# The router's columns move into the gate product of the shared block, and the routing moves later

## Chip, cores and metric

One core of a Trainium2 chip runs the whole program. The metric is device time in microseconds of one execution, lower is better. Before the change it is 539.54 us (median of 3 runs, 538.26 to 539.56).

## What is computed

Two transformer-like layers on 2 x 2048 tokens of 128 features, float32: linear attention with 16 heads, a feed-forward product in int8, an LSTM-like recurrence over the tokens (with a LayerNorm in each cell), and a mixture of 8 experts of 176 units, of which each token uses two, plus a shared expert of 352 units. A LayerNorm with the residual follows each of the four. The part that the change touches, cut:

```python
def _L1_ffn_ref(x, Wg, W1, W2, W3, Ws1, Ws2, Ws3):
    xf = x.reshape(-1, c)
    router = xf @ Wg
    top_logits, idx = jax.lax.top_k(router, K)          # K = 2
    probs = jax.nn.softmax(top_logits.astype(jnp.float32), axis=-1)
    w = jnp.zeros((n, E), x.dtype).at[jnp.arange(n)[:, None], idx].add(probs)
    h = jax.nn.silu(jnp.einsum('tc,ech->eth', xf, W1)) * jnp.einsum('tc,ech->eth', xf, W2)
    y = jnp.einsum('eth,ehc,te->tc', h, W3, w)
    hs = jax.nn.silu(xf @ Ws1) * (xf @ Ws2)
    return y + hs @ Ws3
```

## The kernel before

The tokens are cut into 8 tiles of 512 (NT = 8). A first stage (to about 190 us) does the attention of all tiles. A ramp follows, and then a loop with one body per tile (`moe_tile`), in which three tiles are in work at once. The body of tile t multiplies tile t through the experts, makes the last steps of the recurrence of tile t+1 and its routing (`emit`), and the first steps of the recurrence of tile t+2 (`recur`).

**Blocks.** The 1408 routed and 352 shared hidden units make 14 blocks of up to 128 (NJ = 14): 11 routed ones, in which 16 units of each of the 8 experts lie together, and 3 shared ones (SHARED = 3), the last of 96 units (LASTK). The shared ones come first in a tile, since they need no routing weights: `block_of(j)` gives shared block j for j < 3. So the 96-unit block is j = 2. Each block has, on PE, a gate product and an up product (`up`), and a down product that adds into the output bank (`down`); on ACT the silu (`block_silu`) and the rounded part hid_hi (`block_high`); on DVE the product of the two (`block_product`: for routed blocks first `gu`, which takes the routing weights `w_bc`, then `hid`); on POOL the rest, hid_lo (`block_low`). Every float32 product is made of three matmuls in fp32r: high by high, low by high, high by low (`product3`).

**The order of work is written out by hand.** Every engine has its own program that walks the same steps: in pass j of a body, steps 2j and 2j+1 of `recur`, `quantise` and `emit`, and between them the block work, gate and up three blocks ahead (AHEAD = 3) and down for block j. So in pass 11 PE begins block 0 of the next tile, and block 3, the first routed one, in pass 0 of the next body. An engine does its instructions in the order of its queue, so a wait in front holds all that stand behind it. Semaphores tie the engines together.

**The routing of tile t+1 in the body of tile t** (line numbers of the profile): PE makes the logits in pass 9 (`emit` step 18.5, L1959 and L1961), four times a product of 128 tokens with 16 columns (high and low part of the router weights, `w_router_2`) and one with 8 columns. DVE routes in three parts (`route`): part 0 at step 19 (sum of the logits L1483, maxima, `above`, `arg`), part 1 at step 22 (`in_order` to `chosen`), part 2 at step 23 (`w2x`, `w_units` L1512). Between parts 0 and 2 ACT makes `tanh_arg` (step 21, L704). PE turns `w_units` at step 25 in pass 12 (L1648), and ACT copies the result to `w_bc` (step 26, L709). The first `gu` of block 3 needs it.

**Others around it.** The cell state of tile t+2 comes out of a scan (L1386) at step 21; PE turns it at step 24, DVE takes its statistics (L1294, L1298) at step 24, POOL makes rstd and shift (`norm_std`, L980 to L988) at step 25, ACT the normed `c_norm` (L601) at step 0 of the next body, and PE's int8 product of the tile after it (L1859, step 2 in pass 1) waits for it, because both use bank 6. ACT copies the finished sums to yT (L737) at the start of a body and does the output norms (`x`, L601) in passes 10 and 11.

## Time and profile before

| | |
|---|---|
| time, median of 3 runs | 539.54 us (538.26 to 539.56) |
| profiled execution | 539.21 us, span 537.4 us |
| PE (TensorE matmul) busy | 489.7 us, 91% of the span, 4283 instructions |
| DVE (VectorE) busy | 402.4 us, 75% |
| ACT (ScalarE) busy | 325.3 us, 61% |
| POOL (GpSimd) busy | 303.0 us, 56% |
| granted TensorE clock, mean | 0.990 of full speed |

The span is the time from the first to the last instruction; the execution's own time is some 2 us longer. A matmul's end is modelled, and matmuls overlap: of two that follow each other the starts are the measure, not the durations. In the timelines an entry "xN" is N equal instructions merged, and a bracket gives the idle time of the engine just before and who ended it.

### The profile page before, as it was taken

How to read it: one execution, taken by the hardware profiler on the slowest of the kernel's cores; microseconds unless marked ns; L12 is line 12 of the kernel's file. 1: busy time of each engine (PE TensorE's matmuls, PEld its weight loads, DVE VectorE, ACT ScalarE, POOL GpSimd, SP SyncE). 2: the span in 40 equal slices, each digit the busy share in tenths (PEclk: the TensorE clock that was granted, in tenths of full speed). 3: DMA queues.
4: the chain of work that ended last, by engine and by line, in shares of the span. 5: the costliest groups of instructions: out<-in, count | busy, mean ns of one | idle time of the engine just before them, and what ended most of it. 6: DMA issues, size and time to landing. Idle time of an engine off the chain costs nothing. (4 is left out here: it accounts for less than half of the span.)

```text
span 537.4 us, 12660 instructions
## 1 busy us (share of the span) xinstructions
PE 489.7 (91%) x4283; PEld 393.2 (73%) x4283; DVE 402.4 (75%) x1110; ACT 325.3 (61%) x718; POOL 303.0 (56%) x411
## 2 busy tenths in 40 slices
PE   5899999999999687889999999999999999999994
PEld 3788888888887565667777777777677777777783
DVE  4386596696686867776787887887887886888685
ACT  3654765755753326458657657757657757656653
POOL 8443463463563214176576576676676676657563
PEclk9999999999999889999999999999999999999998
DMA  5610000000000000000000000000000000000001
GB/s 140 151 43 1 22 23 3 23 22 3 2 3 3 1 1 2 1 1 0 2 0 2 20 1 1 21 1 2 20 2 1 21 0 2 21 1 1 21 0 40
DMA packets 15077, 8.36 MB, mean 16 GB/s; under 512 B 1603, under 2 KB 15014, under 8 KB 15014
## 3 DMA queue, kind: packets, MB, share of 16 engines
q1 hardware_dynamic: 15014, 7.56, 5.2%
q8 instruction: 34, 0.56, 0.4%
q14 instruction: 29, 0.24, 0.2%
HBM read 5.46 MB, written 2.10 MB: 14 GB/s over the span
## 5 line engine op out<-in xcount | busy, mean ns | idle before, releaser
L1026 POOL TENSOR_TENSOR hid_lo<-hid,hid_hi 128x512 fp32r<-128x512 f32 (+1 forms) x111 | 143.6, 1295 | 96.9 <-ACT hid_hi L732 93.4
L1530 DVE TENSOR_TENSOR gu<-bank0to,w_bc 128x512 f32<-128x512 f32 x88 | 60.6, 689 | 31.6 <-PE bank0to L1656 29.8
L1652 PE MATMUL bank0to<-x3T_hi,w_hi 128*128 128x512 f32 (+1 forms) x192 | 78.5, 409 | 0.0
L1656 PE MATMUL bank0to<-x3T_lo,w_hi 128*128 128x512 f32 (+1 forms) x192 | 75.9, 395 | 0.1
L1653 PE MATMUL bank0to<-x3T_hi,w_lo 128*128 128x512 f32 (+1 forms) x192 | 75.7, 394 | 0.0
L732 ACT ACTIVATE hid_hi<-hid 128x512 fp32r<-128x512 f32 (+1 forms) x112 | 69.9, 624 | 7.3 <-DVE hid L1538 6.0
L1135 DVE TENSOR_TENSOR scores<-bank0to,causal_half 128x768 f32<-128x768 f32 x32 | 30.6, 956 | 45.4 <-PE bank0to L1723 45.3
L1534 DVE TENSOR_TENSOR hid<-gu,bank0to 128x512 f32<-128x512 f32 x64 | 44.0, 687 | 20.0 <-ACT bank0to L721 18.3
L721 ACT ACTIVATE bank0to<-bank0to 128x512 f32<-128x512 f32 x64 | 37.6, 587 | 29.5 <-PE bank0to L1656 29.4
L1652 PE MATMUL bank<-hid_hi,w_hi 128*128 128x512 f32 (+1 forms) x112 | 44.8, 400 | 0.0
L1656 PE MATMUL bank<-hid_lo,w_hi 128*128 128x512 f32 (+1 forms) x112 | 44.4, 397 | 0.1
L1653 PE MATMUL bank<-hid_hi,w_lo 128*128 128x512 f32 (+1 forms) x112 | 44.3, 395 | 0.0
L1656 PEld LDWEIGHTS bank0to<-x3T_lo,w_hi 128*128 128x128 f32 (+1 forms) x192 | 35.8, 186 | 9.3 <-DVE x3T_lo L1460 0.5
L529 ACT ACTIVATE v_own<-v_tok 32x128 f32<-32x128 f32 x128 | 40.5, 316 | 3.0
L1652 PEld LDWEIGHTS bank0to<-x3T_hi,w_hi 128*128 128x128 f32 (+1 forms) x192 | 35.9, 187 | 7.4 <-ACT x3T_hi L700 0.2
L1653 PEld LDWEIGHTS bank0to<-x3T_hi,w_lo 128*128 128x128 f32 (+1 forms) x192 | 36.0, 187 | 7.3
L1723 PE MATMUL bank0to<-qT,k_heads 32*128 32x64 f32 (+1 forms) x1024 | 36.2, 277 | 0.0
L1723 PEld LDWEIGHTS bank0to<-qT,k_heads 32*128 32x128 f32 x1024 | 32.6, 190 | 4.4 <-issue 1.3
L985 POOL TENSOR_TENSOR rstd<-var_eps,minus_half 128x4 f32<-128x4 f32 x27 | 29.5, 1094 | 4.0
L1765 PE MATMUL bank<-scores,v_own 128*36 128x64 f32 (+1 forms) x1024 | 30.0, 213 | 0.0
L1765 PEld LDWEIGHTS bank<-scores,v_own 128*36 128x36 f32 x1024 | 26.5, 117 | 4.7 <-issue 0.3
L888 POOL TENSOR_SCALAR k_heads<-kT,in_quad 128x512 f32<-128x512 f32 x30 | 20.6, 702 | 12.8 <-DVE kT L1114 12.8
(257 smaller groups left out, 1167.5 us busy)
## 6 DMA issues: line engine op xcount, KB each, us to landing
x_cur<-in_L_attn_x_dram SPq DMA_DIRECT2D x8, 256.0 KB, 2.8
out_dram<-x SPq DMA_DIRECT2D x7, 256.0 KB, 2.3
w_ff<-in_L_ffn_W_dram SPq DMA_DIRECT2D x2, 704.0 KB, 5.8
w_ff<-in_L_ffn_W_dram SPq DMA_DIRECT2D x8, 88.0 KB, 3.8
w_ff<-in_L_ffn_Ws_dram SPq DMA_DIRECT2D x2, 176.0 KB, 6.6
w_nat<-in_L_attn_W_dram SPq DMA_DIRECT2D x1, 256.0 KB, 3.4
out_dram<-x SPq DMA_DIRECT2D x2, 128.0 KB, 1.8
w_raw<-in_L_ffn_weight_int_dram SPq DMA_DIRECT2D x1, 128.0 KB, 3.6
```

The lines of the kernel that those rows point to most:

```text
L529: nc.scalar.activation(v_own[p][32 * r:32 * r + 32, :, QUADS * b:QUADS * (b + 1), r, 0:D], v_tok[p][32 * b:32 * b + 32, :, r::4, 0:D], ACT ...
L721: nc.scalar.activation(ps_g[j % 3][:], ps_g[j % 3][:], ACT.Silu).then_inc(s["silu_ready"], 1)
L732: nc.scalar.activation(hid_hi[b][0:m], hid[b][0:m], ACT.Copy).then_inc(s["hi_ready"], 1)
L1026: nc.gpsimd.tensor_tensor(hid_lo[b][0:m], hid[b][0:m], hid_hi[b][0:m].bitcast(F32), ALU.subtract)\
L1135: nc.vector.tensor_tensor(scores[:], ps_scores, causal_half[:].unsqueeze(1).to_broadcast([P, QUADS, SCORES]), ALU.mult).then_inc(s["masked ...
L1530: nc.vector.tensor_tensor(gu[j % 2][:], ps_u[j % 2][:], w_bc[p][:], ALU.mult)\
L1534: nc.vector.tensor_tensor(hid[b][:], gu[j % 2][:], ps_g[j % 3][:], ALU.mult)\
L1652: nc.tensor.matmul(o, w1, x_hi, start=first, stop=False)
L1653: nc.tensor.matmul(o, w0, x_hi, start=False, stop=False)
L1656: return nc.tensor.matmul(o, w1, x_lo, start=False, stop=last)
L1723: ins = nc.tensor.matmul(ps_scores[:, g, at:at + span], k_heads[p][rows, 4 * n + b, :, :].rearrange("p r j -> p (r j)"), qT[p][rows, end - ...
L1765: ins = nc.tensor.matmul(ps_numT[rows, end - size:end], v_own[p][:, n, QUADS * b + g, :, :].rearrange("p r d -> p (r d)"), scores[:, g, at ...
```

## The change

The 8 columns of the router weights are placed in the weight buffer `w_ff` right behind the shared gate columns, so they are split into high and low with the rest, and the gate product of the 96-unit block makes 104 rows: 96 gate rows and, in partitions 96 to 103, the logits. That block is now j = 0 of a tile. ACT copies the 8 rows of logits from the bank to `logits_T` ahead of the silu of that block, PE turns them with four transposes at step 23 (behind the down product of pass 11), and DVE routes at steps 24, 25 and 26 instead of 19, 22 and 23. ACT's `tanh_arg` moves from step 21 to 25, PE's turn of `w_units` from 25 to 27, ACT's `w_bc` from 26 to 27, behind the silu and the high part of pass 13. The separate router weights, their two operations on POOL and the eight small matmuls of each tile go. In the ramp the same steps are written out in a new order.

```diff
-    W_COLS = 2 * HALL + NJ * P
+    W_COLS = 2 * HALL + EXPERTS + NJ * P
...
+        logits_T = sb("logits_T", [LASTK + EXPERTS, TILE])
...
             up_first()
-            second(20, 21, 22)
-            out(18.5, 19)
+            second(20)
+            logits_out()
+            second(21, 22)
+            out(23, 24)
             begin(0)
-            out(21, 22, 23)
+            out(25, 26)
             begin(1)
             second(24, 25)
             begin(2)
-            out(25, 26)
+            out(27)
...
-            return NJR + j if j < SHARED else j - SHARED
+            return NJR + (j + SHARED - 1) % SHARED if j < SHARED else j - SHARED
...
-            sp.dma_start(w_router[:], Wrouter).then_inc(s["wl_router"], 16)
+            sp.dma_start(w_ff[:, REST + HSH:REST + HSH + EXPERTS], Wrouter).then_inc(s["wl_ff"], 16)
...
-                elif step == 21:
+                elif step == 25:
                     act.wait_ge(s["arg_ready"], t + 1)
...
-                elif step == 26:
+                elif step == 27:
                     act.wait_ge(s["wT_ps"], t + 1)
...
+            def logits_out(t):
+                act.wait_ge(s["g_ps"], NJ * t + 1)
+                act.wait_ge(s["logit_ps"], t)
+                nc.scalar.activation(logits_T[LASTK:LASTK + EXPERTS], ps_g[0][LASTK:LASTK + EXPERTS], ACT.Copy)\
+                  .then_inc(s["logitT_ready"], 1)
+
             def block_silu(t, p, j):
 
                 n = NJ * t + j
                 m = units(j)
+                if j == 0 and t:
+                    logits_out(t)
...
-            pool.wait_ge(s["wl_router"], 16)
-            nc.gpsimd.tensor_copy(w_router_2[:, 0, :], w_router[:]).then_inc(s["router_hi"], 1)
-            pool.wait_ge(s["router_hi"], 1)
-            nc.gpsimd.tensor_tensor(w_router_2[:, 1, :], w_router[:], w_router_2[:, 0, :].bitcast(F32), ALU.subtract)\
-              .then_inc(s["router_ready"], 1)
...
-                elif step in (19, 22, 23):
-                    route(t, (19, 22, 23).index(step))
+                elif step in (24, 25, 26):
+                    route(t, (24, 25, 26).index(step))
...
-                    step(nc.vector.tensor_reduce(logits[:], ps_b[:, 0:SUB * 2 * EXPERTS]
-                                                 .rearrange("p (s a e) -> p s e a", s=SUB, a=2), AX.X, ALU.add))
+                    step(nc.vector.tensor_copy(logits[:].rearrange("p s e -> p (s e)"), ps_b[:, 0:SUB * EXPERTS]))
...
-                elif step == 18.5:
-                    pe.wait_ge(s["x3hi_ready"], t + 1)
-                    pe.wait_ge(s["x3lo_ready"], t + 1)
-                    pe.wait_ge(s["router_ready"], 1)
+                elif step == 23:
+                    pe.wait_ge(s["logitT_ready"], t + 1)
+                    experts = slice(LASTK, LASTK + EXPERTS)
                     for n in range(SUB):
-                        o = 2 * EXPERTS * n
-                        tok = slice(P * n, P * n + P)
-                        nc.tensor.matmul(ps_b[:, o:o + 2 * EXPERTS], x3T_hi[p][:, tok],
-                                         w_router_2[:].rearrange("p a e -> p (a e)"), start=True, stop=False)
-                        ins = nc.tensor.matmul(ps_b[:, o:o + EXPERTS], x3T_lo[p][:, tok], w_router_2[:, 0, :],
-                                               start=False, stop=True)
+                        ins = nc.tensor.transpose(ps_b[:, EXPERTS * n:EXPERTS * (n + 1)],
+                                                  logits_T[experts, P * n:P * n + P], ident[experts, experts])
                     ins.then_inc(s["logit_ps"], 1)
-                elif step == 25:
+                elif step == 27:
                     pe.wait_ge(s["route_step"], ROUTE * (t + 1))
...
-                product3(ps_g[j % 3][0:m], *ff(up_cols(j)[0], m), x3T_hi[p][:], x3T_lo[p][:], True, True,
+                with_logits = m if j else m + EXPERTS
+                product3(ps_g[j % 3][0:with_logits], *ff(up_cols(j)[0], with_logits), x3T_hi[p][:], x3T_lo[p][:], True, True,
```

**DVE, around the boundary of two tiles.** Names: gu and hid are the block products, the first hid from silu_g is block 0 of the next tile, cell the scan of the recurrence. Before, parts 1 and 2 of the routing stand between the scan and the cell's statistics (part 0 stands further up):

```order
L1530 TENSOR_TENSOR gu<-bank0to,w_bc 128x512
L1534 TENSOR_TENSOR hid<-gu,bank0to 128x512
L1386 SCALAR_TENSOR_TENSOR cell_1<-f_gate,carry,iz 128x512
L1392 TENSOR_SCALAR carry<-cell_1,keep 128x1
L1498 TENSOR_TENSOR in_order<-at_least,rev_index 128x32
L1500 SCALAR_TENSOR_TENSOR score_e<-above,in_order 128x32
L1503 MAX sorted_s<-score_e 128x8 x4
L1505 TENSOR_TENSOR chosen<-score_e,sorted_s 128x32
L1538 TENSOR_TENSOR hid<-silu_g,bank0to 128x512
L1509 SCALAR_TENSOR_TENSOR w2x<-tanh_arg,chosen 128x32
L1512 TENSOR_SCALAR w_units<-w2x 128x512
L1294 BN_STATS stats<-bank 128x6 x4
```

Now the statistics (BN_STATS and BN_AGGR) follow the hid of block 0, then part 0 with the copy of the logits, the hid of block 1 and part 1, of which the last three operations, then `w2x` and `w_units`, follow after the last row shown:

```order
L1545 TENSOR_TENSOR hid<-silu_g,bank0to 96x512
L1302 BN_STATS stats<-bank 128x6 x4
L1306 BN_AGGR mv<-stats 128x2 x4
L1491 COPY logits<-bank 128x32
L1494 MAX sorted_l<-logits 128x8 x4
L1496 TENSOR_TENSOR two_largest<-sorted_l 128x4
L1497 TENSOR_TENSOR at_least<-logits,sorted_l 128x32
L1498 TENSOR_TENSOR above<-logits,sorted_l 128x32
L1500 SCALAR_TENSOR_TENSOR arg<-logits,two_largest 128x32
L1545 TENSOR_TENSOR hid<-silu_g,bank0to 128x512
L1505 TENSOR_TENSOR in_order<-at_least,rev_index 128x32
L1507 SCALAR_TENSOR_TENSOR score_e<-above,in_order 128x32
```

Parts 1 and 2 moved behind the statistics, and part 0, which stood ahead of the scan, is now directly before the hid of block 1.

**PE, at the turn of the routing weights.** Bank 5 takes the down products, bank 7 the turned weights. Before, the turn follows the down product of pass 12 and stands ahead of the gate product of block 2:

```order
L1652 MATMUL bank5<-hid_hi0,w_hi 128x512 [waits hi_ready]
L1653 MATMUL bank5<-hid_hi0,w_lo 128x512
L1656 MATMUL bank5<-hid_lo0,w_hi 128x512 [waits lo_ready]
L1648 MATMUL bank7<-ident,w_units 128x128 [waits route_step]
L1648 MATMUL bank7<-ident,w_units 128x128 x3
L1652 MATMUL bank4<-x3T_hi1,w_hi 96x512 [waits hid_ready]
L1653 MATMUL bank4<-x3T_hi1,w_lo 96x512
```

Now it follows the down product of pass 13 and stands ahead of the gate product of block 3:

```order
L1659 MATMUL bank5<-hid_hi1,w_hi 128x512 [waits hi_ready]
L1660 MATMUL bank5<-hid_hi1,w_lo 128x512
L1663 MATMUL bank5<-hid_lo1,w_hi 128x512 [waits lo_ready]
L1655 MATMUL bank7<-ident,w_units 128x128 [waits route_step]
L1655 MATMUL bank7<-ident,w_units 128x128 x3
L1659 MATMUL bank0to3<-x3T_hi1,w_hi 128x512 [waits hid_ready]
L1660 MATMUL bank0to3<-x3T_hi1,w_lo 128x512
```

The turn moved back by three products; ahead of it, behind the down product of pass 11, the turn of the logits stands in front of the turn of the cell.

**ACT, at the copy of the routing weights.** w_bc is that copy, yT the sums of the tile that ends, c_norm the normed cell. Before:

```order
L732 ACTIVATE hid_hi<-hid 128x512
L719 ACTIVATE silu_g<-bank0to 128x512
L732 ACTIVATE hid_hi<-hid 128x512
L709 ACTIVATE w_bc<-bank 128x512
L719 ACTIVATE silu_g<-bank 96x512
L732 ACTIVATE hid_hi<-hid 128x512
L737 ACTIVATE yT<-bank 128x512
L601 ACTIVATE c_norm<-bank,shift,rstd 128x128 x4
```

Now:

```order
L731 ACTIVATE silu_g<-bank0to 128x512
L744 ACTIVATE hid_hi<-hid 96x512
L708 ACTIVATE tanh_arg<-arg 128x32
L731 ACTIVATE silu_g<-bank 128x512
L744 ACTIVATE hid_hi<-hid 128x512
L713 ACTIVATE w_bc<-bank 128x512
L749 ACTIVATE yT<-bank 128x512
L605 ACTIVATE c_norm<-bank,shift,rstd 128x128 x4
```

The copy moved behind the silu and the high part of pass 13, directly ahead of yT and c_norm, and tanh_arg stands ahead of the silu of block 2.

## Rows read from the trace of the kernel before

**Rows 1.** Busy time by windows: us, each engine's busy us (x instructions), PEclk, DMA, GB/s.
```profile
300.00:350.00 50.00, 47.16 (x223) 35.61 (x221) 40.71 (x109) 34.15 (x70) 33.65 (x42) 1.00 0.04 11
```

**Rows 2.** Who waited for whom on PE, 220 to 500 us: us, times, longest.
```profile
PE bank L1648 <- DVE w_units L1512: 3.7, 4, 1.1
```

**Rows 3.** Timeline of PE: start us, us, engine, line, operation [idle before, releaser].
```profile
333.84 0.39 PE L1652 MATMUL bank0to<-x3T_hi,w_hi 128*128 128x512 f32 x1
...
334.54 0.17 PE L1959 MATMUL bank<-w_router,x3T_hi 128*128 128x16 f32 x1
...
335.35 0.48 PE L1652 MATMUL bank<-hid_hi,w_hi 128*128 128x512 f32 x1
...
345.01 0.66 PE L1648 MATMUL bank<-ident,w_units 128*128 128x128 f32 x4
345.42 0.48 PE L1652 MATMUL bank<-x3T_hi,w_hi 128*96 128x512 f32 x1
...
350.09 0.38 PE L1859 MATMUL bank<-w8T,xqT 128*128 128x128 bf16 x4 [0.24 <-ACT c_norm L601]
```

**Rows 4.** Timeline of ACT, the same boundary.
```profile
341.17 0.58 ACT L719 ACTIVATE silu_g<-bank0to 128x512 f32<-128x512 f32 x1
...
344.43 0.63 ACT L732 ACTIVATE hid_hi<-hid 128x512 fp32r<-128x512 f32 x1 [0.30 <-DVE hid L1538]
...
345.70 0.60 ACT L709 ACTIVATE w_bc<-bank 128x512 f32<-128x512 f32 x1 [0.65 <-PE bank L1648]
346.40 0.59 ACT L719 ACTIVATE silu_g<-bank 96x512 f32<-96x512 f32 x1
346.89 0.62 ACT L732 ACTIVATE hid_hi<-hid 128x512 fp32r<-128x512 f32 x1
...
348.44 1.50 ACT L601 ACTIVATE c_norm<-bank,shift,rstd 128x128 f32<-128x128 f32 x4
```

**Rows 5.** Timeline of DVE, in the ramp and at the boundary.
```profile
220.94 0.23 DVE L1483 TENSOR_REDUCE logits<-bank 128x32 f32<-128x64 f32 x1 [0.55 <-PE bank L1961]
...
221.99 0.68 DVE L1538 TENSOR_TENSOR hid<-silu_g,bank0to 128x512 f32<-128x512 f32 x1
...
223.44 0.19 DVE L1505 TENSOR_TENSOR chosen<-score_e,sorted_s 128x32 f32<-128x32 f32 x1
...
337.08 1.28 DVE L1491 TENSOR_TENSOR above<-logits,sorted_l 128x32 f32<-128x32 f32 x1
...
344.32 0.18 DVE L1509 SCALAR_TENSOR_TENSOR w2x<-tanh_arg,chosen 128x32 f32<-128x32 f32 x1
...
344.87 0.88 DVE L1294 BATCH_NORM_STATS2 stats<-bank 128x6 f32<-128x128 f32 x4
...
346.00 0.69 DVE L1538 TENSOR_TENSOR hid<-silu_g,bank0to 128x512 f32<-128x512 f32 x1
```

**Rows 6.** Timeline of POOL, the same boundary.
```profile
337.01 1.30 POOL L1026 TENSOR_TENSOR hid_lo<-hid,hid_hi 128x512 fp32r<-128x512 f32 x1
...
345.23 1.29 POOL L1026 TENSOR_TENSOR hid_lo<-hid,hid_hi 128x512 fp32r<-128x512 f32 x1 [1.48 <-ACT hid_hi L732]
...
348.29 1.29 POOL L1026 TENSOR_TENSOR hid_lo<-hid,hid_hi 128x512 fp32r<-128x512 f32 x1
```

**Rows 7.** Timelines of POOL and DVE in the attention stage.
```profile
70.18 1.02 POOL L902 TENSOR_TENSOR a_rstd<-a_var,minus_half 128x4 f32<-128x4 f32 x1
70.58 0.42 DVE L1099 TENSOR_SCALAR exp_q<-exp_q 128x512 f32<-128x512 f32 x1
...
74.54 1.28 POOL L878 TENSOR_TENSOR x_bo<-x_cur,rows_bc 128x512 f32<-128x512 f32 x1
74.65 1.46 DVE L1109 TENSOR_SCALAR exp_k<-exp_k 128x512 f32<-128x512 f32 x1
```

**Rows 8.** Timeline of PE, the boundary before.
```profile
293.92 0.17 PE L1959 MATMUL bank<-w_router,x3T_hi 128*128 128x16 f32 x1
...
305.12 0.66 PE L1648 MATMUL bank<-ident,w_units 128*128 128x128 f32 x4 [0.89 <-DVE w_units L1512]
```

More of the change, by code:

```diff
@@ L92, in build_program @@
         ln_cols = sb("ln_cols", [P, 2])
-        w_router = sb("w_router", [P, EXPERTS])
-        w_router_2 = sb("w_router_2", [P, 2, EXPERTS], F32R)
         w_hi = sb("w_hi", [P, W_COLS], F32R)
@@ L244, in x1T_bank, with ramp @@
             return pb[7] if t < 3 else pb[6]
-        def ramp(recur, emit, begin, quantise=None, behind=lambda t, step: None, up_first=lambda: None):
+        def ramp(recur, emit, begin, quantise=None, behind=lambda t, step: None, up_first=lambda: None,
+                 logits_out=lambda: None):
             def rounded(t, *steps):
@@ L307, in ramp @@
             begin(2)
-            out(25, 26)
+            out(27)
         s = {n: sem(n) for n in (
-            "wl_square wl_gates wl_int8 wl_rows wl_cols wl_router wl_ff x_loaded out_stored z_set consts_ready "
+            "wl_square wl_gates wl_int8 wl_rows wl_cols wl_ff x_loaded out_stored z_set consts_ready "
             "one_set v_ones state_zero ff_pad_zero w_tr w_tr_copied w8_cast w8T_ready rows_bc_ps rows_bc_ready "
-            "gate_bh_ready quad_ready router_hi router_ready ff_hi ff_split out_rstd out_shift "
+            "gate_bh_ready quad_ready logitT_ready ff_hi ff_split out_rstd out_shift "
             "wT_hi_ready wT_split xThi_ready xTlo_ready xT_ps xT_ready q_ps expq_ready expq_min "
@@ L372, in up_cols @@
                 return P * b, ROUTED + P * b
-            return REST + P * (b - NJR), REST + HSH + P * (b - NJR)
+            return REST + P * (b - NJR), REST + HSH + EXPERTS + P * (b - NJR)
         def block_of(j):
-            return NJR + j if j < SHARED else j - SHARED
+            return NJR + (j + SHARED - 1) % SHARED if j < SHARED else j - SHARED
         def units(j):
@@ L433, in _ @@
                               routed.rearrange("e c h -> c e h")).then_inc(s["wl_ff"], 16)
-                sp.dma_start(w_ff[:, REST + HSH * n:REST + HSH * (n + 1)], shared).then_inc(s["wl_ff"], 16)
-            col = 2 * HALL
+                at = REST + (HSH + EXPERTS) * n
+                sp.dma_start(w_ff[:, at:at + HSH], shared).then_inc(s["wl_ff"], 16)
+            col = 2 * HALL + EXPERTS
             for e in range(EXPERTS):
@@ L805, in begin @@
                     block_high(0, 0, j - 1)
-            ramp(lambda t, step: recur(t, t, step, ps_a=(ps_a, ps_a2)[t]), lambda t, step: emit(t, t, step), begin, quantise)
+            ramp(lambda t, step: recur(t, t, step, ps_a=(ps_a, ps_a2)[t]), lambda t, step: emit(t, t, step), begin, quantise,
+                 logits_out=lambda: logits_out(0))
             moe_tile(0, 0)
@@ L933, in _ @@
                            allow_small_or_imprecise_dtypes=True).then_inc(s["consts_ready"], 1)
-            pool.wait_ge(s["wl_router"], 16)
-            nc.gpsimd.tensor_copy(w_router_2[:, 0, :], w_router[:]).then_inc(s["router_hi"], 1)
-            pool.wait_ge(s["router_hi"], 1)
-            nc.gpsimd.tensor_tensor(w_router_2[:, 1, :], w_router[:], w_router_2[:, 0, :].bitcast(F32), ALU.subtract)\
-              .then_inc(s["router_ready"], 1)
-            pool.wait_ge(s["wl_ff"], 16 * (6 + EXPERTS))
+            pool.wait_ge(s["wl_ff"], 16 * (7 + EXPERTS))
             def add_bias(t):
@@ L2000, in down @@
                 pe.wait_ge(s["hi_ready"], n + 1)
-                product3(ps_y[:], *ff(2 * HALL + P * block_of(j), P, m), hid_hi[b][0:m], hid_lo[b][0:m],
+                product3(ps_y[:], *ff(2 * HALL + EXPERTS + P * block_of(j), P, m), hid_hi[b][0:m], hid_lo[b][0:m],
                          j == 0, j == NJ - 1, ("lo_ready", n + 1))\
@@ L2038, in moe_tile @@
                         up(t, p, NJ - 1)
-                    if not last:
-                        emit(t + 1, 1 - p, 2 * j + 0.5)
                     down(t, p, j)
```

## Prediction

> **What bounds the kernel now.** I read the busy time by windows first, then who waited for whom, then the timelines of the four engines around one tile boundary. In the last 300 us the TensorE (PE) is the bound: 47.16 of 50 us busy at a granted clock of 1.00 [rows 1]. Time is therefore won only by taking work from PE or by removing its waits, and lost by giving it a wait. One of its waits is for `w_units`, 3.7 us over four occasions [rows 2]: the turn of the routing weights stands in PE's queue, and everything behind it waits. I work on the boundary at 334 to 350 us, where tile t's last expert blocks meet tile t+1's first. A product of three matmuls takes PE 0.70 us there (333.84 to 334.54). The router's eight small matmuls take 0.81 (334.54 to 335.35), and the first matmul after such a group runs about 0.09 longer than its pitch, so 0.90. A turn of four transposes takes 0.41 when it had to wait (345.01 to 345.42), 0.35 when not, and again 0.09: 0.44 [rows 3].
>
> **The change, part by part.**
>
> *Router product against turn of logits.* Eight matmuls (0.90) leave, four transposes of an 8 x 128 tile come. No row shows such a transpose. Bounds: nearly nothing, if time went with the 8 rows, and 0.50, the waited turn of 128 rows; I take 0.44, as the nearest row also moves 128 columns of weights each time. That is 0.46 saved per tile, 3.7 us over eight tiles if nothing else moved. The Trainium skill (TensorE: Matmul & The Clock Gate, "LDWEIGHTS (loading the stationary operand)") says that a load's time goes with its columns and not with its rows; by it the 0.44 stays, and with the lower bound the sum would be 3.5 us less at most. No run here shows it.
>
> *Eight more output rows in the gate product.* Free: a matmul with 96 output rows has the same pitch as one with 128 (345.42) [rows 3]. The block is made first now instead of third, at the same size.
>
> *ACT's copy of the logits.* It stands before the silu of block 0 and behind two output norms. A silu of 96 rows takes 0.59 and the one of 128 rows 0.58, so 8 rows of 512 I price at 0.58 too; the other end is 0.2. It delays that silu and the high part queued behind it by 0.5; PE wants this block's high part only three blocks later, which hides it.
>
> *The rest.* POOL loses two tiny operations and splits 313 columns for 312, in a stage where PE is the bound: nothing. The router weights' DMA keeps its place in SP's queue. DVE's reduction becomes a copy: at most 0.1.
>
> *Routing later.* This decides. DVE's routing was spread over three places from which PE's turn was two blocks away. Now it starts only when the logits are turned, behind the cell statistics, and all of it stands between there and the end of block 13 of the old tile. The walk through the boundary, all times on the old clock of this boundary:
>
> PE from 334.54 has nine products before the turn of logits (down 9, z gate, gate and up 13, down 10, o gate, gate and up 0, down 11): 334.54 + 9 x 0.70 = 340.84. ACT: the silu of 341.17 [rows 4] comes 0.90 earlier with PE, at 340.27, and the copy of the logits takes its place until 340.85. So the logits turn at 340.90, and the turn of the cell, next in PE's queue, at T = 341.31. From T PE has 0.44 and six products left: it stands at the turn of `w_units` at 341.31 + 0.44 + 4.20 = 345.95.
>
> DVE's statistics start 0.69 after T, as `w_bc` starts 0.69 after its turn (345.01, 345.70) [rows 3, 4], and take 1.13 (344.87 to 346.00). From the reading of logits to the next hid takes 1.05 undisturbed (220.94 to 221.99) [rows 5]; the last two-input operation, `arg`, is asked for 0.95 after the start, at T + 2.77.
>
> In that moment POOL comes. Its hid_lo of block 0 starts 1.39 (a waited turn to the silu of the product behind it, 345.01 to 346.40) + 0.49 + 0.80 (344.43 to 345.23) after T: T + 2.68, within 0.1 of `arg` [rows 3, 4, 6]. What happens then is on record: `above`, asked for at 337.08, took 1.28, where an operation of the same size takes 0.18 (`w2x`, 344.32), until just after hid_lo had ended at 338.31 [rows 5, 6]. So route part 0 ends with that hid_lo, at E = T + 2.68 + 1.30 = 345.29. Then hid of block 1 from E + 0.07, and `chosen` starts 1.45 after it (221.99 to 223.44) [rows 5], E + 1.52, then `w2x` at E + 1.73 and `w_units` at E + 1.94, each about 0.2 behind the one before (from `w2x` to PE's turn it is 0.69 undisturbed, 344.32 to 345.01) [rows 3, 5]. But POOL's next hid_lo starts 3.06 after the one before (345.23 to 348.29, with a norm between them) [rows 6], at E + 1.76, just ahead of `w_units`. That is a one-input operation of 128 x 512 in SBUF; its nearest likeness, `exp_k`, took 1.46 under an x_bo of POOL and ended 0.29 after it (76.11 to 75.82) [rows 7]. So `w_units` ends at E + 3.06 + 0.29 = 348.64, and the turn can start at W = 348.69. **PE waits 2.7 us** where it waited 0 or 0.9.
>
> What is queued behind: on ACT `w_bc` now stands directly ahead of the yT copy and of `c_norm`, and PE's next awaited instruction, the int8 product, needs all of `c_norm`. From W: 0.69 to `w_bc`, 0.50 each for it and yT at ACT's pitch (0.49), 1.65 from the start of `c_norm` to the int8 product (348.44 to 350.09) [rows 3, 4]: W + 3.34 = 352.03, against 350.09. PE alone would need 2.6 from W, so ACT ends last.
>
> Boundaries alternate. An odd one takes 11.20 from router to turn (293.92 to 305.12, with 0.89 of wait) where the even one takes 10.47 [rows 3, 8]. So even ones lose 1.94, odd ones 1.94 - 0.73 = 1.21, 1.57 in the mean, and there are five with an int8 product behind them: +7.9. The sixth has none; there only the start of the product behind the turn counts: 349.19 against 347.61 (345.51 + three products) even, 1.58, odd 0.85; it is odd, +0.9. The seventh has neither cell nor int8 product: I take the mean of 0.85 and 1.58, +1.2. In the ramp the int8 product waits for `c_norm` behind the same routing, and DVE does about the same before it: 0, between -1 and +1. The saved router products are inside this walk.
>
> Sum: 7.9 + 0.9 + 1.2 = +10.0. The profiled execution took 539.21 us (span 537.4), so **549.2 us**; the median of the three runs, 539.54, lies 0.3 above it, which is below what matters. About 0.3% (1.6 us) is what a measurement of this kernel can tell from no change.
>
> **Rivals.**
>
> 1. *`arg` just ahead of POOL.* If it is asked for 0.1 earlier (the copy is shorter than the reduction), part 0 and hid run through; then `in_order` waits for the hid_lo, `w_units` ends at E + 1.6 and W = 346.9. The int8 product comes at 350.24: even +0.15, odd -0.58, mean -0.2, five times -1.1; sixth -0.9, seventh 0. **537.2 us.** For it: the race is decided by 0.1. Against: that is at the favourable edge, and every other start of the routing waits.
>
> 2. *Only the second block misses.* `w_units` gets in before the second hid_lo: W = E + 1.73 + 0.69 = 347.7, the int8 product at 351.05, mean +0.6, sum with the last two +3: **542.3 us.** For it: the operations lie 0.2 apart.
>
> 3. *Faster, the routing hidden.* If `w_units` is ready when PE comes to the turn, nothing replaces the 0.46 of the router and the waits that go. Point of decision: `w_units` ended before 345.95 on this clock, that is the routing undisturbed by POOL and started a microsecond earlier than I find, for instance ahead of the statistics. Then the int8 product comes at 345.95 + 3.34 = 349.29: even -0.8, odd -1.5, five times -1.2, the last two -3.5: **530 us.** For it: undisturbed, DVE needs only 1.05 + 1.45 + 0.2 + 0.7 = 3.4 from the copy to the turn. Against: with the statistics that is 5.2 from T, and PE has 4.64, even if POOL never came.
>
> 4. *POOL's power also shuts DVE out.* Under POOL's `a_rstd` a one-input `exp_q` took 0.42, no longer than 512 elements need [rows 7]. So I let `in_order` run under the rstd of the norm between the two hid_lo. If it must wait for it, `chosen` is asked for after the second hid_lo has begun and W is E + 3.8 = 349.1: 0.4 to 0.5 more per boundary, **552.2 us.** The Trainium skill (SBUF — State Buffer, "Who interferes with whom") has it that the loser of the shared pair is blocked for the whole instruction, and names two-input DVE operations against POOL operations that read SBUF; by that rule the sum is this one, and the row on `exp_q` speaks against it.
>
> **Numbers.** Forecast 0.42, rival 1 0.18, rival 2 0.15, rival 3 0.12, rival 4 0.08, anything slower still 0.05. Faster by over 0.3% (below 537.6) is rival 3 and half of rival 1: 0.21. No difference is the other half and a little of the rest: 0.13. Slower: 0.66. The range 536.5 to 553 holds rivals 1, 2, 4 and the forecast, 0.83.
>
> **What would show it.** In the profile after: `w_units` waits on PE of 2 to 3 us at each of seven boundaries, some 18 us in total; an `above` or `arg` of about 1.2 us and a `w_units` of over 1 us each time; the cell's turn without its wait; `w_bc`, yT and `c_norm` back to back on ACT, with PE waiting for `c_norm`. Waits for `w_units` under 1 us would refute the walk at its centre; long waits with `w_units` at 0.43 would be rival 2; a turn of logits far below 0.35 would refute only its price.

## The result and the profile after

The changed kernel takes **560.79 us** (median of 4 runs, 558.5 to 563.88), against 539.52 for the kernel before on the same chip: ratio 1.040, 95% interval 1.0377 to 1.0424. That is 21 us more, where I had forecast 10. Its profiled execution took 563.88 us (span 561.9), the longest of the four, so its sums stand some 3 us high.

PE's waits from 190 to 560 us in the kernel after (us in total, times, longest); before, PE waited 3.7 us for `w_units` in 220 to 500 [rows 2]:

```profile
PE bank L1655 <- DVE w_units L1519: 22.3, 8, 3.8
PE bank L1655 <- ACT x L605: 7.3, 14, 1.2
PE bank L1866 <- ACT c_norm L605: 3.2, 2, 2.7
```

The waits stand at every boundary: 0.91 at 268.73, four of 3.8 between 311.87 and 445.65, 2.79 at 489.40, 2.46 at 526.33, and 0.99 in the ramp. One of the four, on the timeline of PE (start, length; they answer to [rows 3]):

```profile
347.97 0.41 PE L1963 MATMUL bank<-ident,logits_T 8*128 8x8 f32 x4
348.31 0.66 PE L1655 MATMUL bank<-ident,cell 128*128 128x128 f32 x4
...
356.93 1.11 PE L1655 MATMUL bank<-ident,w_units 128*128 128x128 f32 x4 [3.78 <-DVE w_units L1519]
357.69 0.78 PE L1659 MATMUL bank0to<-x3T_hi,w_hi 128*128 128x512 f32 x1
358.26 0.63 PE L1660 MATMUL bank0to<-x3T_hi,w_lo 128*128 128x512 f32 x1
...
361.68 0.59 PE L1866 MATMUL bank<-w8T,xqT 128*128 128x128 bf16 x4
```

On DVE, from the cell's statistics to `w_units` (they answer to [rows 5]):

```profile
349.27 0.88 DVE L1302 BATCH_NORM_STATS2 stats<-bank 128x6 f32<-128x128 f32 x4
...
350.35 0.15 DVE L1491 COPY logits<-bank 128x32 f32<-128x32 f32 x1
...
351.03 1.29 DVE L1497 TENSOR_TENSOR at_least<-logits,sorted_l 128x32 f32<-128x32 f32 x1
...
352.45 0.68 DVE L1545 TENSOR_TENSOR hid<-silu_g,bank0to 128x512 f32<-128x512 f32 x1
353.05 0.18 DVE L1505 TENSOR_TENSOR in_order<-at_least,rev_index 128x32 f32<-128x32 f32 x1
...
354.19 1.22 DVE L1516 SCALAR_TENSOR_TENSOR w2x<-tanh_arg,chosen 128x32 f32<-128x32 f32 x1
355.45 1.42 DVE L1519 TENSOR_SCALAR w_units<-w2x 128x512 f32<-128x512 f32 x1
```

And POOL in the same microseconds (they answer to [rows 6]):

```profile
350.98 1.29 POOL L1034 TENSOR_TENSOR hid_lo<-hid,hid_hi 96x512 fp32r<-96x512 f32 x1 [0.46 <-ACT hid_hi L744]
...
352.78 1.03 POOL L993 TENSOR_TENSOR rstd<-var_eps,minus_half 128x4 f32<-128x4 f32 x1
...
354.11 1.26 POOL L1034 TENSOR_TENSOR hid_lo<-hid,hid_hi 128x512 fp32r<-128x512 f32 x1
355.32 1.26 POOL L954 TENSOR_TENSOR x_b<-x_all,rows_bc 128x512 f32<-128x512 f32 x1
```

Read the two together. `at_least` is asked for 0.05 behind a hid_lo and ends with it (352.32 to 352.27). `w2x` is asked for 0.08 behind the next and ends with it. `w_units` then starts just behind a third operation of POOL, `x_b`, and ends after it. Three operations that need 0.2, 0.2 and 0.43 took 3.9. Then ACT makes `w_bc` at 358.07, yT at 358.57 and `c_norm` from 359.05 on, yet the int8 product has no wait in brackets: PE itself was late. Why, the busy time by windows shows (window, its length, busy us of PE, PEld, DVE, ACT, POOL with the instructions in brackets, the granted clock, the share of the DMA engines, GB/s; PEld is PE's loading of weights):

```profile
352.00:354.00 2.00, 1.14 (x5) 0.57 (x4) 1.90 (x11) 1.23 (x3) 1.71 (x5) 1.00 0.00 0
354.00:356.00 2.00, 0.00 (x0) 0.00 (x0) 1.86 (x3) 0.00 (x0) 2.00 (x3) 0.81 0.00 0
356.00:358.00 2.00, 1.07 (x5) 1.08 (x6) 1.47 (x2) 0.00 (x0) 0.59 (x1) 0.50 0.00 0
358.00:360.00 2.00, 2.00 (x7) 1.52 (x6) 0.00 (x0) 1.93 (x5) 0.00 (x0) 0.50 0.00 0
360.00:362.00 2.00, 2.00 (x8) 1.29 (x7) 1.33 (x2) 1.59 (x4) 0.25 (x1) 0.50 0.00 0
362.00:364.00 2.00, 2.00 (x12) 1.67 (x10) 0.29 (x2) 0.94 (x2) 1.03 (x1) 0.98 0.00 0
```

While PE stood idle, its clock fell to the lower level, 1.2 GHz, and stayed there until about 362: the three matmuls of a product start 0.43 apart instead of 0.23.

### The profile page after: what moved, and what is told of

Read it like the earlier page. It is cut to its first block, busy times and chain, and to the rows that moved or that the text cites. A ratio compares the mean times of both kernels' runs of the same rounds, so it can differ in the third digit from the quotient of the medians.

```text
span 561.9 us, 12602 instructions
## 1 busy us (share of the span) xinstructions
PE 496.5 (88%) x4251; PEld 397.2 (71%) x4251; DVE 409.5 (73%) x1110; ACT 328.8 (59%) x726; POOL 305.8 (54%) x409
## 4 chain that ended last, share of the span: by engine, by line
PE 51%; DVE 19%; issue 12%; ACT 9%; POOL 7%; POOLq 0%; DVEq 0%; DMA 0%; SPq 0%; ACTq 0%
PE bank L1655 7%; PE bank0to L1730 5%; PE bank0to L1659 5%; PE bank0to L1663 5%; PE bank0to L1660 5%; PE bank L1663 4%; PE bank L1659 4%; PE bank L1660 4%; PE bank L1747 4%; ACT x L605 4%; PE bank L1772 3%; POOL hid_lo L1034 3%; POOL rstd L993 2%; DVE w2x L1516 2%; ACT hid_hi L744 1%
## 5 line engine op out<-in xcount | busy, mean ns | idle before, releaser
L1034 POOL TENSOR_TENSOR hid_lo<-hid,hid_hi 128x512 fp32r<-128x512 f32 (+1 forms) x111 | 145.9, 1315 | 119.2 <-ACT hid_hi L744 118.0
L1659 PE MATMUL bank0to<-x3T_hi,w_hi 128*128 128x512 f32 (+1 forms) x192 | 82.5, 430 | 0.0
L1663 PE MATMUL bank0to<-x3T_lo,w_hi 128*128 128x512 f32 (+1 forms) x192 | 78.1, 407 | 0.1
L1660 PE MATMUL bank0to<-x3T_hi,w_lo 128*128 128x512 f32 (+1 forms) x192 | 78.1, 407 | 0.0
L1663 PE MATMUL bank<-hid_lo,w_hi 128*128 128x512 f32 (+1 forms) x112 | 45.7, 408 | 0.1
L1663 PEld LDWEIGHTS bank0to<-x3T_lo,w_hi 128*128 128x128 f32 (+1 forms) x192 | 37.4, 195 | 10.0 <-DVE x3T_lo L1468 0.5
L1659 PEld LDWEIGHTS bank0to<-x3T_hi,w_hi 128*128 128x128 f32 (+1 forms) x192 | 37.6, 196 | 7.3 <-ACT x3T_hi L704 0.2
L1660 PEld LDWEIGHTS bank0to<-x3T_hi,w_lo 128*128 128x128 f32 (+1 forms) x192 | 37.6, 196 | 7.2
```

The costliest lines, as they stand in the source:

```text
L1034: nc.gpsimd.tensor_tensor(hid_lo[b][0:m], hid[b][0:m], hid_hi[b][0:m].bitcast(F32), ALU.subtract)\
L1659: nc.tensor.matmul(o, w1, x_hi, start=first, stop=False)
L1660: nc.tensor.matmul(o, w0, x_hi, start=False, stop=False)
L1663: return nc.tensor.matmul(o, w1, x_lo, start=False, stop=last)
```

## The experiments

My theory after the result: the late routing is shut out by POOL (held up until an operation of POOL ends) at places that the new order lines up, three now, with `x_b`, and PE pays a second time through its clock. Rivals: the merge itself costs (copy, turn, the new block order); ACT's chain ends last, as the prediction had it.

**1. The order alone.** The kernel before with its eight router matmuls, but the routing at the changed kernel's steps:

```diff
-                elif step in (19, 22, 23):
-                    route(t, (19, 22, 23).index(step))
+                elif step in (24, 25, 26):
+                    route(t, (24, 25, 26).index(step))
...
-                elif step == 25:
+                elif step == 27:
                     pe.wait_ge(s["route_step"], ROUTE * (t + 1))
```

> The kernel before with the routing alone moved (DVE steps 24, 25, 26, PE's turn of w_units and ACT's w_bc at 27); the router keeps its eight matmuls at step 18.5, and the blocks their order. Theory 1 (the late routing makes the loss, with POOL's locks and a fallen clock behind it): the loss of the change and 3.7 us more, less what part 0 gains by finding its logits ready, 558 to 566 us, with waits for w_units of 2.5 to 4 us. Rival (the merged product makes it: ACT's copy ahead of the silu, the turn of logits ahead of the cell's): near the kernel before, 538 to 545 us.

Measured 555.83 us, ratio 1.0311 (1.0279 to 1.0342); `w_units` waits 16.9 us over eight. So 17 of the 21 us come with the later place of the routing alone. The time lies below the 558 to 566 us of the theory: I had added the router's 3.7 us to the whole loss, but the loss here is smaller. The blocked ones are `arg` and `w_units`, each by one hid_lo, with waits of 2.6, which is the picture that the prediction had drawn for the changed kernel:

```profile
349.93 1.29 DVE L1493 SCALAR_TENSOR_TENSOR arg<-logits,two_largest 128x32 f32<-128x32 f32 x1
...
352.88 0.19 DVE L1509 SCALAR_TENSOR_TENSOR w2x<-tanh_arg,chosen 128x32 f32<-128x32 f32 x1
353.11 1.39 DVE L1512 TENSOR_SCALAR w_units<-w2x 128x512 f32<-128x512 f32 x1
```
```profile
352.95 1.26 POOL L1026 TENSOR_TENSOR hid_lo<-hid,hid_hi 128x512 fp32r<-128x512 f32 x1
```

`w2x` starts 0.07 ahead of this hid_lo and gets through; in the changed kernel it starts 0.08 behind it and does not, and that makes room for the third collision.

**2. Fill the wait.** The changed kernel with 12 matmuls whose result nobody uses ahead of each turn of `w_units` in the loop, so that PE works while it would wait:

```diff
+                    if t:
+                        pe.wait_ge(s["route_step"], ROUTE * t + 1)
+                        for _ in range(12):
+                            nc.tensor.matmul(ps_b[:], wT_hi[:, 0, :], w_hi[:, 0:TILE], start=True, stop=True)
                     pe.wait_ge(s["route_step"], ROUTE * (t + 1))
```

> The changed kernel with 12 dummy matmuls (128x512, into bank 7, which is overwritten by the turn) ahead of each turn of w_units in the loop: 2.8 us of work in a wait of 3.8 us, so PE reaches the turn before w_units is ready and the dummies cost nothing by themselves. Theory 1 (the wait of 3.8 us also makes the granted clock fall to 0.5 for some 6 us, which costs PE 1.5 to 2 us per boundary): the clock stays at 1.0 through the boundaries, the turn starts as late as before, 549 to 553 us. Rival (the clock does not follow PE's idleness, or what runs at half clock is hidden behind ACT's c_norm anyway): 559 to 562 us.

Measured 556.21 us, 1.0312 (1.0268 to 1.0356), between the two forecasts. `w_units` comes no earlier, and this kernel does more work, but it is 4.6 us faster than the changed one. The clock in its windows is 1.00 from 250 to 550, as here, in the same stretch of the boundary:

```profile
354.00:356.00 2.00, 0.99 (x8) 0.56 (x6) 1.97 (x3) 0.00 (x0) 1.19 (x1) 1.00 0.00 0
356.00:358.00 2.00, 2.00 (x11) 1.46 (x9) 0.44 (x2) 1.78 (x5) 0.00 (x0) 1.00 0.00 0
```

And the turn and the int8 product of that boundary:

```profile
355.53 0.65 PE L1655 MATMUL bank<-ident,w_units 128*128 128x128 f32 x4 [1.01 <-DVE w_units L1519]
...
358.85 0.38 PE L1866 MATMUL bank<-w8T,xqT 128*128 128x128 bf16 x4 [0.51 <-ACT c_norm L605]
```

From one int8 product to the next it takes 43.14 (272.59 to 445.15, four tiles), against 44.59 in the changed kernel (272.05 to 450.41): 1.45 less per tile, with the clock kept up. The gain is smaller than I expected since the int8 product now waits 0.51 for `c_norm`, and since the fill costs time at boundaries where the wait was short.

**3. `add_bias` one step later on POOL.**

```diff
-                if step == 0 and t > 1:
+                if step == 1 and t > 1:
                     add_bias(t)
```

> The changed kernel with POOL's add_bias (x_b, 1.28 us, reads and writes SBUF) moved behind the next hid_lo, one step later. Theory 1 (w_units is shut out by this operation after it was shut out by hid_lo, which my prediction left out): w_units ends 1.0 us earlier, the wait is 2.7 us as predicted; if the clock then stays up, 549 us as predicted, if it falls in some boundaries, up to 556. Rival (w_units is blocked anyway, or the clock falls as before): 558 to 561 us.

Measured 554.46 us, 1.0275 (1.024 to 1.031). The line of DVE and that of PE at the same boundary:

```profile
348.06 1.22 DVE L1516 SCALAR_TENSOR_TENSOR w2x<-tanh_arg,chosen 128x32 f32<-128x32 f32 x1
349.32 0.43 DVE L1519 TENSOR_SCALAR w_units<-w2x 128x512 f32<-128x512 f32 x1
```
```profile
349.80 0.66 PE L1655 MATMUL bank<-ident,w_units 128*128 128x128 f32 x4 [2.78 <-DVE w_units L1519]
```

`w_units` is back to 0.43 and the wait to the 2.7 that I had predicted; the operation that hid_lo holds up is now `w2x` (1.22). And where the clock did not fall (266 to 312 us), one tile takes 41.93 (268.99 to 310.92), against 40.25 before (269.57 to 430.58, four tiles): 1.68 more, where the walk in the prediction had 1.57 in the mean. After other waits of 2.7 (at 349.80, 434.64, 477.60) the clock did fall.

**4. The routing's operands in PSUM.** `at_least`, `in_order`, `sorted_s`, `chosen` and `w2x` lie in bank 7, the logits are read from their bank, and `two_largest`, a sum of two inputs in SBUF, becomes a reduction of one, so that each two-input operation of the routing has an operand outside SBUF (cut):

```diff
-        w2x = sb("w2x", [P, SUB, EXPERTS])
+        w2x = pb[7][:, 288:288+SUB*EXPERTS].rearrange("p (s e) -> p s e", s=SUB)
...
-                    step(nc.vector.tensor_tensor(at_least[:], logits[:], second(sorted_l), ALU.is_ge))
+                    step(nc.vector.tensor_tensor(at_least, in_bank, second(sorted_l), ALU.is_ge))
```

> The changed kernel with one operand of each two-input routing operation in PSUM, w2x in PSUM too, and the sum of the two largest as a reduction: no operation of the routing then reads two tensors from SBUF or one in the fast mode. Theory 1 (POOL shuts these operations out): above, arg, w2x and w_units all run in their 0.2 to 0.7 us whatever POOL does, the wait for w_units falls to about 1 us (5.2 to 5.5 us of DVE work against 4.6 us of PE work behind the cell's turn), the clock stays up, 535 to 541 us. Rival (the order alone makes the wait, statistics and hid among the routing): the wait stays above 2 us and the time above 548 us.

Measured 539.16 us (median of 10; one execution of 1584.61 lies far off, unexplained), 0.9987 (0.9969 to 1.0006): **the whole loss is gone**. DVE and POOL at the boundary:

```profile
344.28 0.19 DVE L1498 TENSOR_TENSOR bank<-bank,sorted_l 128x32 f32<-128x32 f32 x1
...
346.37 0.20 DVE L1517 SCALAR_TENSOR_TENSOR bank<-tanh_arg,bank 128x32 f32<-128x32 f32 x1
346.60 0.69 DVE L1520 TENSOR_SCALAR w_units<-bank 128x512 f32<-128x512 f32 x1
```
```profile
344.24 1.29 POOL L1034 TENSOR_TENSOR hid_lo<-hid,hid_hi 96x512 fp32r<-96x512 f32 x1 [0.47 <-ACT hid_hi L744]
```

`at_least` starts 0.04 behind the hid_lo, as before, and takes 0.19 instead of 1.29. `w_units` pays 0.26 more for its PSUM input and takes 0.69 at all eight places. Order, merge, copy and turn are those of the changed kernel, so none of them makes the loss without POOL's operations in the way. The waits left are 0.93 to 0.96 at five boundaries.

**5. The same in the kernel before.** Its logits, `at_least`, `in_order`, `sorted_s`, `chosen` and `w2x` in PSUM, and the same reduction.

> The kernel before with logits, at_least, in_order, sorted_s, chosen and w2x in a bank of PSUM, so that each two-input operation of the routing but score_e, whose inputs are above (SBUF) and in_order (PSUM), has at least one operand outside SBUF; the computation is unchanged. Theory (the two-input operations in SBUF are what POOL's hid_lo shuts out): above is no longer 1.28 us but 0.15 to 0.25 everywhere, the odd boundaries' wait for w_units of 0.89 goes, and the time falls by four or five times 0.7: 536 to 538 us, ratio 0.993 to 0.998. Rival (the wait of the odd boundaries comes from other work in DVE's queue, not from POOL): waits stay near 0.9 and the time at 539 to 540.

Measured 535.65 us, 0.9933 (0.9915 to 0.9951). In the loop no turn of `w_units` waits any more. The kernel before paid the same toll, only less of it, and with the toll gone from both, the kernel before is still 0.5% ahead of the changed one (0.9933 against 0.9987; 39.62 us from one int8 product to the next against 40.28). That is the lateness of the routing less what the merge saves; the two are not separated here.

**6. Part 0 of the routing ahead of the cell's statistics**, in the changed kernel:

```diff
+                    if j == 12 and not last:
+                        emit(t + 1, 1 - p, 2 * j)
                     if t + 2 < NT:
                         recur(t + 2, p, k, 2 * j)
...
-                    if not last:
+                    if j != 12 and not last:
                         emit(t + 1, 1 - p, 2 * j)
```

> The changed kernel with one swap on DVE: part 0 of the routing stands ahead of the cell's statistics instead of behind them. Theory (place in DVE's queue against POOL's hid_lo decides): arg is asked for some 1.1 us earlier and gets in ahead of the hid_lo of block 0, in_order takes the block instead (about 1 us), and w_units is done near or before the next hid_lo: waits for w_units of 0.9 to 1.5 us instead of 3.8, the clock at 1.00 through the boundaries, and 542 to 547 us. Rival (all of part 1 slips behind the second hid_lo anyway, or c_norm, whose statistics come 1.1 us later, becomes the last arrival): waits of 2.5 us or more, or a wait of 1 us moved to c_norm, and 550 us or more.

Measured 543.05 us, 1.0067 (1.0049 to 1.0084); waits of 0.86 to 1.21 at six boundaries and one of 2.44 at the last. A place 1.1 us earlier in one queue takes away 18 of the 21 us: `at_least` to `arg` are through at 342.8, before the hid_lo of 342.94:

```profile
341.86 0.64 DVE L1496 TENSOR_TENSOR two_largest<-sorted_l 128x4 f32<-128x4 f32 x1
...
342.63 0.18 DVE L1500 SCALAR_TENSOR_TENSOR arg<-logits,two_largest 128x32 f32<-128x32 f32 x1
```
```profile
341.19 1.29 POOL L1034 TENSOR_TENSOR hid_lo<-hid,hid_hi 128x512 fp32r<-128x512 f32 x1 [2.21 <-ACT hid_hi L744]
342.94 1.29 POOL L1034 TENSOR_TENSOR hid_lo<-hid,hid_hi 96x512 fp32r<-96x512 f32 x1 [0.46 <-ACT hid_hi L744]
```

One collision is left, of `two_largest` (0.64 for 0.17) with the end of the hid_lo before.

**7 to 9. All together, and two orders more.** Run 7 has edits 3, 4 and 6. Run 8 adds `w_bc` behind yT and `c_norm` on ACT, run 9 also PE's turn of `w_units` behind `up` of block 3 in the next body:

```diff
 # run 8, ACT
-                elif step == 27:
+                elif step == 27 and isinstance(t, int) and t == 0:
+                    weights_out(t, p)
...
+                    if j == 0 and begun:
+                        weights_out(t, p)
 # run 9, PE
-                elif step == 27:
+                elif step == 27 and isinstance(t, int) and t == 0:
+                    weights_turned(t)
...
+                    if j == 0 and not (isinstance(t, int) and t == 0):
+                        weights_turned(t)
```

> The changed kernel with three edits together: the routing's operands in PSUM (as in e4_psum), add_bias one step later on POOL (as in e3_bias_later), part 0 of the routing ahead of the cell's statistics (as in e6_route_first). Theory (DVE's chain is then undisturbed, 3.4 us from the copy to the turn, and 1.1 us earlier): waits for w_units of 0 to 0.3 us; what is left of the boundary is ACT's chain w_bc, yT, c_norm, on which the int8 product waits 0.5 to 1.2 us: 533 to 538 us. Rival (the statistics are now what is late: c_norm comes 1.1 us later and the int8 product waits for it instead): the time stays at 539 us or above with the wait moved to c_norm.

> e7_psum_first with w_bc behind yT and c_norm in ACT's queue, from the second tile on. Theory (the int8 product waits for c_norm because w_bc stands ahead of it on ACT): the int8 product no longer waits (0.5 us or more per boundary less), and the time is 1 to 3 us below that of e7_psum_first. Rival (w_bc's new place makes the routed blocks' gu late, or the turn of c_norm, which needs w_bc read, becomes late): a new wait of PE for hid or c_norm appears and the time is the same or higher.

> e8_w_bc_behind with PE's turn of w_units one product later, behind up of block 3 of the tile it is for. Theory (in e8_w_bc_behind the turn waits 1.00 us at five boundaries because it stands one product too early, and nothing behind it is short of time): the waits for w_units go to 0, and the time falls by up to 5 us, to 529 to 532 us. Rival (PE then meets another wait of the same length a few products later, for c_norm, for hid of block 3 or for y_moe, because DVE and ACT get w_bc later): the waits change their name and the time stays at 533 to 535 us.

Measured 538.06 us (0.9984, 0.9973 to 0.9994), 534.14 (0.991, 0.9895 to 0.9925) and **531.78** (0.9865, 0.9843 to 0.9887), the fastest kernel of the study. Run 7 missed its 533 to 538 by a hair, and its reason by more: it was to leave waits for `w_units` of 0 to 0.3, but waits of 1.00 stayed, and those for `y_moe` grew to 1.1, as they had in run 3. Run 8 did what it should, the int8 product no longer waits, and gave 3.9 us where 1 to 3 were expected. In run 9 no turn in the loop waits, but half of the gain went to `y_moe` (6.2 us over four, 3.1 in run 8), so it gave 2.4 of the hoped 5 us.

**10 and 11. Who is last at the int8 product.** `w_bc` behind `c_norm` on ACT alone (10), and in the filled kernel of run 2 (11).

> The changed kernel with w_bc behind yT and c_norm on ACT from the second tile on, nothing else. Theory (from the turn of w_units to the int8 product PE itself is last, because it runs at half of its clock there, and not ACT's chain as the prediction had it): the int8 product did not wait for c_norm in these boundaries, so taking w_bc out of its way gives nothing: 559 to 562 us, ratio 1.036 to 1.043. Rival (the prediction's W + 3.34, ACT's chain last): about 0.5 us less per boundary, 2.5 to 3 us in all: 556 to 558 us.

> e2_fill (12 idle matmuls ahead of each turn of w_units, which hold the granted clock at 1.00) with w_bc behind yT and c_norm on ACT. Theory (at the full clock ACT's chain is last, and only then): the wait of the int8 product for c_norm, 0.51 in e2_fill, goes at five boundaries, and the time is 2 to 3 us below the 556.2 us of e2_fill: 553 to 554.5 us. Rival (ACT's order never matters): the same 556 us as e2_fill.

Measured 558.45 us (1.0372, 1.0343 to 1.04) and 553.49 (1.0257, 1.0232 to 1.0281). Run 11 is 2.7 us under run 2, as expected, and though the two intervals just touch, its trace is clear: the int8 product's waits of 0.51 in the loop are gone. At the full clock ACT's chain is last. Run 10 fell between the two theories: its interval overlaps the changed kernel's. Its trace has no wait of the int8 product for `c_norm`, and neither has that of the changed kernel at the four boundaries with waits of 3.8, which supports PE as the last there; but the half-clock stretch in it was also shorter at two boundaries (311 to 313 us is at 0.67 already), so I don't count the 2.3 us for either.

**12. The router's matmuls back in run 9**, to price the merge.

> e9_turn_behind_up with the router's own product back: eight small matmuls per tile, the 96-unit block third again, no copy and no turn of logits; the order of the routing, its operands in PSUM, add_bias, w_bc and the turn of w_units as in e9_turn_behind_up. Theory (with every wait of the routing gone, the merge is worth what PE saves, 0.90 - 0.44 = 0.46 per tile, 3.7 us in all, as the prediction priced it): 534.5 to 536.5 us against 531.8 of e9_turn_behind_up. Rival (the merge's copy on ACT and the block's new place cost what it saves elsewhere): 530.5 to 532.5 us, no difference from e9_turn_behind_up.

Measured 544.28 us, 1.0089 (1.0069 to 1.0109): neither theory. One line of DVE and one of POOL show what came in between:

```profile
359.37 2.96 DVE L1344 TENSOR_TENSOR y_ffn<-y_ffn,x_b 128x512 f32<-128x512 f32 x1 [0.28 <-POOL x_b L952]
```
```profile
359.23 2.54 POOL L1032 TENSOR_TENSOR hid_lo<-hid,hid_hi 128x512 fp32r<-128x512 f32 x2
```

`add_bias`, moved later in run 3 to spare `w_units`, makes DVE's addition of `x_b` late. It needs 0.69. Here it starts behind a hid_lo that is followed at once by another, and waits for both. `y_moe` behind it is late, and PE waits 2.7 for it at four boundaries (10.9 us, against 6.2 in run 9); behind three of these waits the granted clock fell as well (0.50 from 324 to 328 us). In run 9 the same operation also starts under the first of two hid_lo, but takes 1.70, and the second hid_lo lasts 1.76 instead of 1.29:

```profile
352.07 1.70 DVE L1352 TENSOR_TENSOR y_ffn<-y_ffn,x_b 128x512 f32<-128x512 f32 x1 [0.32 <-POOL x_b L960]
```
```profile
351.92 1.30 POOL L1040 TENSOR_TENSOR hid_lo<-hid,hid_hi 128x512 fp32r<-128x512 f32 x1
353.17 1.76 POOL L1040 TENSOR_TENSOR hid_lo<-hid,hid_hi 128x512 fp32r<-128x512 f32 x1
```

There DVE got in between the two and POOL was the one held up. What decides that seam no run shows, and I have not split the 12.5 us between run 9 and run 12 into their parts. So the merge was not priced by a whole kernel. What stays is its own rows: the turn of the logits below.

## Why the prediction was wrong

**Right: the direction and the first half of the mechanism.** The routing arrives late, `w_units` is what PE waits for, and hid_lo of POOL is what blocks the chain ahead of it. The hid_lo of block 0 came at T + 2.67 (forecast 2.68). A two-input operation of part 0, asked for 0.05 behind it, took 1.29; it was `at_least` and not `arg`, which two places further would have been asked for at T + 2.9 and not at T + 2.77. T, the cell's turn, waits no more. `w_bc`, yT and `c_norm` are back to back. ACT's copy of the logits took 0.59 (priced 0.58).

**Right: the turn of the logits.** Priced 0.44. In the first boundary the last matmul ahead of it starts at 262.33, so the next would start at 262.56; the turn pushes it to 262.99, 0.43 later:

```profile
262.65 0.41 PE L1963 MATMUL bank<-ident,logits_T 8*128 8x8 f32 x4
262.99 0.66 PE L1655 MATMUL bank<-ident,cell 128*128 128x128 f32 x4
```

The Trainium skill (TensorE: Matmul & The Clock Gate, "LDWEIGHTS (loading the stationary operand)") has a load's time go with columns, not rows; with 128 columns each, the trace agrees: a load of 8 rows took 136 ns in the median, one of the 128 rows of the cell 141, and a turn takes 0.34 from its start to the next one's, as against 0.35 for 128 rows in the kernel before (261.87 to 262.22; the one of [rows 3] took 0.41). At the later boundaries PE stood another 0.15 ahead of the turn (302.43 to 302.90 where 0.23 is the pitch), waiting for ACT's copy of the logits; so there it costs 0.58, and the merge saves 0.32 to 0.47 per tile.

**Wrong, the first step that failed: "`w_units` at E + 1.94", held by the next hid_lo until "E + 3.06 + 0.29".** I let one operation of POOL end the blocking and looked at POOL only as far as the next hid_lo. `w2x` came at E + 1.87 instead of E + 1.73 and so just behind that hid_lo, which held it to its end; `add_bias` of the next body follows hid_lo at once (`x_b`, 355.32), and `w_units` met `x_b`. W, the start of the turn of `w_units`, came at T + 8.62 instead of T + 7.38, and the wait was 3.8 instead of 2.7. Run 3 isolates it: 1.0 us per boundary in the waits, 6.3 us in all with what the clock adds.

**Wrong, the second: "PE alone would need 2.6 from W, so ACT ends last", W + 3.34.** It holds at a granted clock of 1.00 only: the int8 product came at W + 4.75, since PE's three products behind the turn ran at the lower level (in run 2, with the clock kept up, it came at W + 3.32, behind `c_norm`). Run 2 prices it at 1.45 per tile. The walk had no term for the clock at all. The one wait of this length in the kernel before, 2.64 ahead of the int8 product at 230.74, had left the clock at 1.00, so that trace would not have warned me either.

**The sum.** Per tile in the loop: 1.68 as in the walk (forecast 1.57, run 3 where its clock stayed), 1.0 for `x_b`, 1.45 for the clock: 4.1, against 4.34 measured (44.59 less 40.25). The four periods from 272.05 to 450.41 so lie 11.1 above the forecast. Up to the first of them it is 0.9: the first boundary waited only 0.91, but the clock stood at the lower level in the ramp (228 to 236 us), where I had forecast nothing; in run 3, where it did not, the same stretch took 40.10 instead of 42.30. From 450.41 to the end it is 2.6: waits of 2.79 and 2.46, and a fallen clock behind the second. Together 14.6 of the 14.7 us by which the profiled execution lies above the forecast. The clock's part varies: after the same wait of 3.78 the turn at 401.69 took 0.66, the fall came only behind it, and the int8 product at W + 3.61.

**Rivals.** Rival 1 (just ahead of POOL) happened at one boundary: `arg` was asked for at 265.67, hid_lo at 265.66, and it took 0.18; `in_order` took 0.66 and the wait was 0.91. Rival 2 (long waits with `w_units` at 0.43) is run 3's picture, though not its reason: there `w2x` was blocked, and where the clock stayed its price was that of the forecast. Rival 3 fell. Run 6 met the half of its condition that says "started a microsecond earlier", which took away most of the loss but still left waits of 1.2; undisturbed as well (run 7), the turn still waited 1.0. Rival 4 fell: `in_order` ran in 0.18 under POOL's rstd (353.05 under 352.78). The rule that the prediction set beside this rival does not hold for this pair; the measurement decides.

## What to carry to other kernels

Before moving a chain of small DVE operations, write down every POOL operation near its new place, also of other stages, and ask which of the chain have both inputs in SBUF: in these traces one that was asked for 0.05 behind the start of a POOL operation of 96 or 128 x 512, or later, lasted until that ended. One asked for 0.01 behind it got through (`arg` at 265.67), and so did some that fell between two such operations (`at_least` at 521.57). Putting one operand in PSUM (here five or six small tensors in a bank that is free at that time) took the routing out of POOL's way and made both the old and the new order faster. And waits of PE as long as these (2.4 us and more) have to be costed with the clock that may fall behind them, not alone. Moving the operation in the way (run 3) gave 6.3 us here, but later made a new collision for the operation that used its result (run 12).

## What the hardware showed unasked

- **A blocked DVE operation can wait for more than one POOL operation.** `y_ffn` took 2.96 under two hid_lo back to back (2.54, run 12), 0.69 alone, and 1.70 where it got in between the two (run 9); then the second hid_lo took 1.76 instead of 1.29.
- **One-input operations can be blocked too.** `w_units` from SBUF took 1.42 under `x_b`, 0.43 alone. The same from PSUM took 0.69, under a hid_lo too (run 4: 223.09 under one from 222.60 to 223.89). The Trainium skill (SBUF — State Buffer, "Who interferes with whom") has it that copies and tensor_scalar can contend with POOL in a mode that uses both ports; the traces agree as far as they go: the operation of 0.43 was held up, the slower one of 0.69 ran through in run 4.
- **POOL's power of 128x4 holds nobody up** (`in_order` 0.18 under 1.03), though it is a two-input operation over a POOL operation that reads SBUF. MAX8 (0.37 at 520.95) and the statistics (0.88 at 349.27) ran under a hid_lo at their usual length.
- **The clock after a wait.** It fell after all four waits of 3.8 (at 401.69 only behind the turn), after some of 2.4 to 2.8 (526.33 here, 477.60 in run 3) and not after others (489.40 here, 307.61 and 392.76 in run 3), and after none of 1.2 or less in the loop of run 6. The wait ahead of the int8 product in the ramp, 2.6 to 2.7 in both kernels, left it at 1.00 before (226 to 238 us) and at the lower level here (228 to 236). What decides between equal waits these runs don't show.
